# New keys rounded into high and low parts, and each attention score as two runs of three 320-column passes

**Trace summary.** How to read it: one execution, slowest core, us unless ns; L and a number is a source line. 1 busy time by engine, 2 the same in 40 slices (tenths; PEclk the granted TensorE clock), 3 DMA queues, 4 the chain that set the end, 5 groups by cost and what they waited for, 6 DMA issues and landing times. The chain is left out here.

```text
span 1392.6 us, 26967 instructions
## 1 busy us (share of the span) xinstructions
PE 1367.8 (98%) x7344; PEld 1152.4 (83%) x7344; DVE 962.3 (69%) x2053; ACT 861.2 (62%) x2198; POOL 636.3 (46%) x793
## 2 busy tenths in 40 slices
PE   7999999989999999999999999999999999999997
PEld 6888899977888888888888888888888888888885
DVE  5754466677667678776666787776667877666774
ACT  3432244467666667776666687766667777666664
POOL 3010200044555556555555566555556555555552
PEclk9999999999999999999999999999999999999999
DMA  6446225433222224232222334122223342222210
GB/s 222 136 130 185 80 79 180 163 129 103 54 54 54 54 68 130 86 85 55 55 56 56 86 113 116 53 56 56 56 56 115 97 119 54 55 56 56 56 52 16
DMA packets 128624, 121.20 MB, mean 87 GB/s; under 512 B 86849, under 2 KB 108482, under 8 KB 125426
## 3 DMA queue, kind: packets, MB, share of 16 engines
q1 hardware_dynamic: 119338, 81.55, 20.7%
q0 software_dynamic: 7984, 33.73, 7.6%
q10 hardware_dynamic: 1152, 4.19, 0.8%
HBM read 111.01 MB, written 13.50 MB: 89 GB/s over the span
## 5 line engine op out<-in xcount | busy, mean ns | idle before, releaser
L641 POOL TENSOR_SCALAR prob<-prob,rden 128x640 f32<-128x640 f32 x256 | 215.5, 847 | 241.1 <-DVE rden L1914 240.7
L1432 ACT CAST pt_h<-ps 128x512 fp32r<-128x512 f32 x320 | 184.4, 587 | 224.4 <-PE ps L1053 222.2
L1920 DVE TENSOR_TENSOR pt_l<-ps,pt_h 128x512 fp32r<-128x512 f32 x320 | 217.2, 688 | 129.5 <-ACT pt_h L1432 129.4
L1426 ACT ACTIVATE prob<-ps,negmax 128x640 f32<-128x640 f32 x256 | 205.9, 806 | 56.7 <-DVE negmax L1909 55.9
L1909 DVE CUSTOM_DVE_ANT_0 ps<-ps,mask,rs_q 128x640 f32<-128x640 f32 x256 | 225.9, 883 | 16.6 <-PE ps L1037 16.6
L1053 PE MATMUL ps<-ident,prob 128*128 128x128 f32 x1280 | 182.8, 273 | 1.0 <-POOL prob L641 1.0
L1053 PEld LDWEIGHTS ps<-ident,prob 128*128 128x128 f32 x1280 | 154.0, 141 | 27.0 <-POOL prob L641 1.9
L744 PE MATMUL ps<-w_h,x_hl 128*128 128x512 f32 x384 | 159.1, 414 | 0.2 <-DVE w_l L1839 0.2
L746 PE MATMUL ps<-w_h,x_hl 128*128 128x512 f32 x384 | 151.1, 393 | 0.0
L745 PE MATMUL ps<-w_l,x_hl 128*128 128x512 f32 x384 | 150.4, 392 | 0.0
L636 POOL TENSOR_TENSOR part_s<-q_raw,turn 128x512 f32<-128x512 f32 x62 | 80.0, 1290 | 109.8 <-ACT q_raw L1399 109.8
(11 more groups left out here) (273 smaller groups left out, 3217.4 us busy)
## 6 DMA issues: line engine op xcount, KB each, us to landing
kc<-in_k_cache SPq DMA_DIRECT2D x512, 32.0 KB, 1.7
vc<-in_v_cache SPq DMA_DIRECT2D x512, 32.0 KB, 1.8
x_hl<-x_scratch POOLq DMA_DIRECT2D x30, 512.0 KB, 3.8
w_raw<-in_w SPq DMA_DIRECT2D x8, 1024.0 KB, 4.9
turn<-turn_scratch SPq DMA_DIRECT2D x31, 256.0 KB, 2.7
w_raw<-in_wq POOLq DMA_DIRECT2D x6, 1024.0 KB, 6.1
w_raw<-in_wo POOLq DMA_DIRECT2D x6, 1024.0 KB, 5.6
w_gu<-in_w_gu SPq DMA_DIRECT2D x11, 512.0 KB, 3.8
```

Of the source, the lines that this page charges most:

```text
L641: pool.tensor_scalar(prob[s][:, h], prob[s][:, h], rden[:, s, h:h + 1], 1.0, ALU.mult, ALU.mult).then_inc(prob_ready, 1)
L1426: act_e.activation(prob[s][:, h], s_ps[:, h % 2, 0:KEYS], ACT.Exp, bias=negmax[:, s, h:h + 1], scale=-1.0, accum_out=den[:, s, h:h + 1]).t ...
L1432: act_e.copy(pt_h[(s + t) % 2][:], ps[:, PT[t % 2]]).then_inc(pt_high, 1)
L1920: dve.tensor_tensor(pt_l[x][:], ps[:, PT[t % 2]], pt_h[x][:].bitcast(F32), ALU.subtract).then_inc(pt_low, 1)
```

**Timings so far.**

| | before |
|---|---|
| median of 3 runs | 1394.19 us (1393.56 to 1394.42) |
| profiled execution, its own time | 1394.78 us |
| its span, first to last instruction | 1392.6 us |
| granted TensorE clock, mean | 0.999 of full speed |
| TensorE matmul busy (PE) | 1367.8 us, 98% |
| TensorE weight load busy (PEld) | 1152.4 us, 83% |
| VectorE (DVE) / ScalarE (ACT) / GpSimd (POOL) busy | 962.3 / 861.2 / 636.3 us |

**Task.**

```python
q = _rope(_rmsnorm(q, q_norm_w), pos)
k = _rope(_rmsnorm(k, k_norm_w), pos)
kc = k_cache[block_table].reshape(bsz, L, HK, D)      # L = 512
k_all = jnp.concatenate([kc, k], axis=1)              # 640 keys
scores = jnp.einsum('bqhd,bkhd->bhqk', q, k_all) * SCALE
scores = jnp.where(valid[:, None, None, :], scores, -1e+30)
probs = jax.nn.softmax(scores, axis=-1)
o = jnp.einsum('bhqk,bkhd->bqhd', probs, v_all)
return jnp.einsum('bse,de->bsd', o.reshape(bsz, seqlen, HQ * D), Wo)
```

**Change tried.** The high and low parts of the keys get 640 columns instead of 512. The 128 new keys of each head stay in one full-precision tile, `k_new`, from which ScalarE writes their high part (`high_new_k`) and GpSimd their low part (`low_new_k`) behind the cached columns. The full-precision copy of the queries (`q_t`, `copy_q`) is gone. A score is now six passes: three over the first 320 columns of keys, three over the other 320, each run in a PSUM bank of its own. Tiles move in SBUF to make room, and waits change accordingly.

```diff
--- before.py
+++ after.py
@@ -125,8 +125,9 @@
     ar = Region(r_arena, 38 * KB + 512)
     prob = [ar.take(f"prob{i}", [P, REP, KEYS]) for i in range(2)]
     o_h, o_l = (ar.take(f"o_{n}", [P, REP, T], F32R) for n in "hl")
-    q_t = [ar.take(f"q_t{i}", [P, REP, T]) for i in range(2)]
-    k_new = [ar.take(f"k_new{i}", [P, HB, T]) for i in range(2)]
+    v_l1 = ar.take("v_l1", [P, CACHED // P, DH], F32R)
+    k_new = ar.take("k_new", [P, HB, T])
+    ar.at += 3 * KB
     x_hl = [ar.take(f"x_hl{i}", [P, 2, KD, T], F32R) for i in range(2)]
     x_h, x_l = ([x_hl[i][:, n] for i in range(2)] for n in range(2))
     junk = ar.take("junk", [P, 2, DH], BF16)
@@ -149,8 +150,11 @@
     for n, tiles in (("h", vn_h), ("l", vn_l)):
         tiles.append(ov.take(f"vn_{n}1", [P, HB, DH], F32R))
     ov = Region(r_xb, 16 * KB)
-    k_h, k_l = ([ov.take(f"k_{n}{i}", [P, NPAGE, PAGE], F32R) for i in range(2)] for n in "hl")
-    v_h, v_l = ([ov.take(f"v_{n}{i}", [P, CACHED // P, DH], F32R) for i in range(2)] for n in "hl")
+    k_h, k_l = ([ov.take(f"k_{n}{i}", [P, KEYS], F32R) for i in range(2)] for n in "hl")
+    v_h = [ov.take(f"v_h{i}", [P, CACHED // P, DH], F32R) for i in range(2)]
+    v_l = [ov.take("v_l0", [P, CACHED // P, DH], F32R), v_l1]
+    kc_h, kc_l = ([k[:, 0:CACHED].rearrange("p (j t) -> p j t", t=PAGE) for k in tiles] for tiles in (k_h, k_l))
+    kn_h, kn_l = ([k[:, CACHED:KEYS] for k in tiles] for tiles in (k_h, k_l))
 
 
     xh = Region(r_acc, 16 * KB).take("xh", [P, PAIRS, KD, 2 * T], F32R)
@@ -269,7 +273,9 @@
 
     with ExitStack() as ctx:
         ps = ctx.enter_context(nc.psum_tensor("ps", [P, 8, 512], F32))
-        s_ps = ps[:, 0:4, :].rearrange("p (s b) n -> p s (b n)", s=2)
+        SPLIT_AT = KEYS // 2
+        S_FROM = 512 - SPLIT_AT
+        s_ps = ps[:, 0:4, :].rearrange("p (s b) n -> p s (b n)", s=2)[:, :, S_FROM:S_FROM + KEYS]
         PT, OB, PJ = (4, 5), 6, 7
         TD_TURNED = [ps[0:STACK, 2 * i, 384:384 + P] for i in range(2)]
 
@@ -326,7 +332,7 @@
         squared, ms_ready, rstd_ready = sem("squared"), sem("ms_ready"), sem("rstd_ready")
         k_raw_ready, q_raw_ready, k_read, k_roped, q_sine, q_roped = sem("k_raw_ready"), sem("q_raw_ready"), sem("k_read"), sem("k_roped"), sem("q_sine"), sem("q_roped")
         q_cosine, q_high = sem("q_cosine"), sem("q_high")
-        k_turned, k_taken, q_turned, q_taken = sem("k_turned"), sem("k_taken"), sem("q_turned"), sem("q_taken")
+        k_turned, k_high, k_taken, q_turned = sem("k_turned"), sem("k_high"), sem("k_taken"), sem("q_turned")
         scored, masked, exp_done, rden_ready, prob_ready = (
             sem("scored"), sem("masked"), sem("exp_done"), sem("rden_ready"), sem("prob_ready"))
         pt_full, pt_high, pt_low, pv_done = sem("pt_full"), sem("pt_high"), sem("pt_low"), sem("pv_done")
@@ -491,7 +497,7 @@
             def load_cache(m, par, keys=True, values=True):
 
                 if keys:
-                    wait(sp, kc_low, 2 * m - 2)
+                    wait(sp, kc_low, 4 * m - 5)
                 if values:
                     wait(sp, vc_low, 2 * m - 2)
                 b, k = m % NB, m // NB
@@ -645,7 +651,12 @@
 
                 pool.wait_ge(kc_high, 2 * m + s + 1)
                 wait(pool, scored, 8 * m + 4 * s - 4)
-                pool.tensor_tensor(k_l[s][:], kc[par][:, :, s, :], k_h[s][:].bitcast(F32), ALU.subtract).then_inc(kc_low, 1)
+                pool.tensor_tensor(kc_l[s], kc[par][:, :, s, :], kc_h[s].bitcast(F32), ALU.subtract).then_inc(kc_low, 1)
+
+            def low_new_k(m, s):
+                pool.wait_ge(k_high, HB * m + s + 1)
+                wait(pool, scored, 8 * m + 4 * s - 4)
+                pool.tensor_tensor(kn_l[s], k_new[:, s], kn_h[s].bitcast(F32), ALU.subtract).then_inc(kc_low, 1)
 
             def low_v(m, par, s):
                 pool.wait_ge(vc_high, 2 * m + s + 1)
@@ -665,8 +676,10 @@
             sine_q(0, 0, 0)
             low_k(0, 0, 0)
             rstd_q(0, 0)
+            low_new_k(0, 0)
             sine_q(0, 0, 1)
             low_k(0, 0, 1)
+            low_new_k(0, 1)
             low_v(0, 0, 0)
             rstd_q(0, 1)
             for h in range(REP):
@@ -699,6 +712,7 @@
                     scale_probs(j, 1, 1)
                 if k:
                     rstd_q(k[0], k[2])
+                    low_new_k(k[0], 0)
                 if v:
                     scale_probs(j, 1, 2)
                     scale_probs(j, 1, 3)
@@ -712,6 +726,8 @@
                 next_weights(phase, 0, 0, blk)
                 if v:
                     scale_probs(j, 0, 0)
+                if k:
+                    low_new_k(k[0], 1)
                 next_weights(phase, 0, 1, blk)
                 if k:
                     sine_q(*k)
@@ -1019,29 +1035,24 @@
 
                 if h == 0:
                     pe.wait_ge(q_low, j + 1)
-                    pe.wait_ge(kc_low, j + 1)
+                    pe.wait_ge(kc_low, 2 * j + 2)
                     if is_step(j, 0):
                         pe.wait_ge(td_low, NB)
                         pe.wait_ge(k_raw_ready, 2)
                         pe.wait_ge(vn_low, 2)
                 wait(pe, exp_done, 4 * j + h - 1)
-                slot = h % 2
-                to = s_ps[:, slot, 0:CACHED]
-                pe.matmul(to, q_h[s][:, h], k_h[s][:].rearrange("p j t -> p (j t)"), start=True, stop=False)
-                pe.matmul(to, q_h[s][:, h], k_l[s][:].rearrange("p j t -> p (j t)"), start=False, stop=False)
-                pe.matmul(to, q_l[s][:, h], k_h[s][:].rearrange("p j t -> p (j t)"), start=False, stop=True)
-                if h == 0:
-                    pe.wait_ge(q_taken, j + 1)
-                    if s == 0:
-                        pe.wait_ge(k_taken, m + 1)
-                pe.matmul(s_ps[:, slot, CACHED:KEYS], q_t[s][:, h], k_new[par][:, s], start=True, stop=True
-                          ).then_inc(scored, 1)
+                for half in range(2):
+                    cols = slice(half * SPLIT_AT, (half + 1) * SPLIT_AT)
+                    to = s_ps[:, h % 2, cols]
+                    pe.matmul(to, q_h[s][:, h], k_h[s][:, cols], start=True, stop=False)
+                    pe.matmul(to, q_h[s][:, h], k_l[s][:, cols], start=False, stop=False)
+                    mm = pe.matmul(to, q_l[s][:, h], k_h[s][:, cols], start=False, stop=True)
+                mm.then_inc(scored, 1)
 
             def turn_probs(i, s, t):
                 if t == 1:
                     queries = min(i + 2, GROUPS) if isinstance(i, int) else i + 2
                     pe.wait_ge(q_low, queries)
-                    pe.wait_ge(q_taken, queries)
                 else:
                     wait(pe, pt_low, KT * i + t - (t > 0))
                     if is_step(i, 0) and t == 0:
@@ -1402,20 +1413,20 @@
                 act_e.wait_ge(q_raw_ready, 2 * m + s + 1)
                 square(10 * m + 2 + 4 * s, q_raw, REP, ss_q[:, s])
 
-            def take_k(m, par):
+            def take_k(m):
                 act_e.wait_ge(k_turned, m + 1)
-                wait(act_e, scored, 8 * m - 8)
-                act_e.copy(k_new[par][:], ps[:, PJ, 0:HB * T]).then_inc(k_taken, 1)
+                wait(act_e, kc_low, 4 * m)
+                act_e.copy(k_new[:], ps[:, PJ, 0:HB * T]).then_inc(k_taken, 1)
+
+            def high_new_k(m, s):
+                act_e.wait_ge(k_taken, m + 1)
+                wait(act_e, scored, 8 * m + 4 * s - 4)
+                act_e.copy(kn_h[s], k_new[:, s]).then_inc(k_high, 1)
 
             def take_q(m, s):
                 act_e.wait_ge(q_turned, 2 * m + s + 1)
                 wait(act_e, scored, 8 * m + 4 * s - 4)
                 act_e.copy(q_h[s][:], ps[:, q_bank(m, s)]).then_inc(q_high, 1)
-
-            def copy_q(m, s):
-                act_e.wait_ge(q_turned, 2 * m + s + 1)
-                wait(act_e, scored, 8 * m + 4 * s - 4)
-                act_e.copy(q_t[s][:], ps[:, q_bank(m, s)]).then_inc(q_taken, 1)
 
             def exp_scores(j, s, h):
                 act_e.wait_ge(masked, 4 * j + h + 1)
@@ -1435,7 +1446,7 @@
 
                 act_e.wait_ge(k_loaded[par], 16 * NPAGE * (m // 2 + 1))
                 wait(act_e, scored, 8 * m + 4 * s - 4)
-                act_e.copy(k_h[s][:], kc[par][:, :, s, :]).then_inc(kc_high, 1)
+                act_e.copy(kc_h[s], kc[par][:, :, s, :]).then_inc(kc_high, 1)
 
             def high_v(m, par, s):
                 act_e.wait_ge(v_loaded[par], 16 * NPAGE * (m // 2 + 1))
@@ -1475,10 +1486,11 @@
             split_piece(W_Q[1], 0, 0)
             split_piece(W_Q[1], 1, 0)
             high_x2(NB - 1)
-            take_k(0, 0)
+            take_k(0)
+            high_new_k(0, 0)
+            high_new_k(0, 1)
             keep_x(NB - 2)
             take_q(0, 0)
-            copy_q(0, 0)
             store_x(NB - 2)
             take_v(1, 1)
             take_raw_k(1, 1)
@@ -1489,7 +1501,6 @@
             exp_scores(0, 0, 0)
             exp_scores(0, 0, 1)
             take_q(0, 1)
```

(11 more changed lines are left out.)

**Estimate beforehand.** TensorE was taken to bound the attention stage. From 1394.2 us, 14.7 us for 256 scores and 2 us for scores before transposes, 16.7 in all, came off: 1377.5 us, range 1371 to 1386.

**Effect.** The edit saved 0.59% of the run time.

The changed kernel took 1384.91 us, median of 4 runs (1384.24 to 1386.83); the kernel before, beside it, 1393.88 us (1392.58 to 1394.42). The ratio is 0.9941, with a 95% interval of 0.9928 to 0.9953: 0.6% faster, 9.0 us, where 16.7 us were forecast.

A forecast was written before the change was run, and what follows sets the result against it.

The forecast's parts named there:

- TensorE sets the pace: Attention stage: TensorE, busy 100.00 of 100 us, bounds it, as long as the new keys' parts come in time.
- The side work is covered: ScalarE swaps a 0.62 us copy for two casts; GpSimd's low part, about 0.4 us, fits its free time.
- The strongest way to slower: Late GpSimd subtraction, 0.5 us in each of 32 steps; weight loads hold short passes at 0.19 us: about 1465 us.
- The full-precision product costs 0.23 us with what it does to its follower: In each score, the product with 128 new keys takes 0.14 us and costs its follower 0.09; it goes.
- The price of a 320-column pass, from the price of 512 columns by columns alone: Score passes: 0.23 us for 512 columns gives 0.144 for 320; growth 0.172 us a score, gain 14.7 us over 256.
- 2 us more for the scores in front of transposes: Some 64 scores: product seems to stretch eight transposes to 0.79 us; up to 0.09 us more each, 2 us taken.
- The weight loads stay hidden: Score passes: short passes, each with its own weight load, cost by their columns; six of 320 take 0.86 us.
- The pair of 256-column products on which the forecast leaned: Two products starting 0.23 us apart as a pair, each with its own weight load; basis for pricing 320-column passes.
- the 0 to 6 us in front of transposes: Range of the extra gain in some 64 scores before transposes, up to 0.09 us each; 2 us taken.

The follow-up runs named there:

- second set: The changed kernel run again, not edited, against the kernel before: 1384.11 us, ratio 0.9932 (0.9915 to 0.9948).

**Why the prediction was right in direction and in range, but forecast nearly twice the gain.**

The forecast was 1377.5 us, 16.7 us less than before, with a range of 1371 to 1386. The kernel took 1384.91 us, 9.0 us less, and in a second set of runs 10.4 us less. The main cause of the gain is that a score's work on TensorE went from 0.91 us (three passes of 512 columns and one full-precision product of 128) to 0.875 us (six passes of 320). In two scores in a row this is 1.82 us before and 1.75 us after. Over all scores it makes 33.64 - 33.33 = 0.31 us a step (one sequence and one pair of key heads, eight scores), 9.9 us over 32 steps.

- **TensorE sets the pace: right.** Its rows are busy for 100.00 of the 100 us from 400 to 500 before and after. Doing the full-precision product of each score twice made the kernel 48.2 us longer, and leaving it out made it 44.3 us shorter.
- **The side work is covered: right.** ScalarE's casts and GpSimd's subtractions for the new keys, without the copy of the queries and with the scores in their old form, gave 1393.16 us against 1392.91. ScalarE lost 19 us of busy time there and GpSimd gained 28, and neither showed. The strongest way to slower that was named did not come: GpSimd's low part was ready 1.5 us ahead of its reader, and the short passes took 0.146 us and not 0.19.
- **The full-precision product costs 0.23 us with what it does to its follower: right in sum, wrong in its parts.** A second product in a row cost 0.22 us, and leaving the product out of a pair of scores saved 0.225 us each. It was read as 0.14 us and a cost of 0.09 us for its follower. There is no such cost: the row of its follower starts early. The Trainium skill, page "FP8 and Floating Point Precision", section "TensorE Precision Notes", says that true FP32 takes four passes through the array. Four times 128 columns at 2.4 GHz are an estimate of 0.213 us, and the trace agrees, with 0.22 to 0.225 us.
- **The price of a 320-column pass, from the price of 512 columns by columns alone: mis-sized.** The forecast scaled 0.23 us down to 0.144 us, and had 0.92 us a score before and 0.8625 after, a gain of 0.0575 us. Measured in pairs: 0.91 and 0.875, a gain of 0.035; 0.039 over all scores. A pass of 512 columns costs 0.228 us (2.74 us for twelve in a row before) and one of 320 costs 0.146. A straight line through these two has 0.43 ns for each column and 8 ns for each pass. By this line the 384 more columns of a score cost 0.165 us and its three more passes 0.024, together 0.19 where the forecast had 0.172. The line is worked out from two points; the kernels with shorter passes met another limit, so no run shows the 8 ns by itself. The Trainium skill, page "TensorE: Matmul & The Clock Gate", section "Back-to-back issue gap", gives for a matmul taken by itself columns over 2.4 GHz and 2.5 ns. That is an estimate of 0.136 us for 320 columns and 0.216 for 512; the measured 0.146 and 0.228 decide here. The gain was a difference of 0.06 between sums near 0.9, so errors of 0.01 in each took a third of it: 14.7 - 9.9 = 4.8 of the 7.7 us that were missing.
- **2 us more for the scores in front of transposes, because the product seemed to stretch the eight transposes behind it: wrong.** Eight transposes took 0.79 us behind a full-precision product, 0.80 behind short passes, and 0.79 with the product left out. Four take 0.35 to the start of the next row, but the pass behind them then takes 0.32 instead of 0.23, so four cost 0.44, and eight cost 0.79 + 0.09 = 0.88. Nothing was stretched, and these 2 us were not there to gain.
- **The weight loads stay hidden: right at 320 columns, and nearer the edge than the forecast said.** Passes of 212 to 216 columns, three runs of three instead of two, started 0.11 us apart, the pace of their loads, and the kernel took 1410.37 us. With runs of 512 and 128 columns, whose short passes cost 0.11 us as well, it took 1412.41 us. The pair of 256-column products on which the forecast leaned (0.115 us each) stands just above that floor. The Trainium skill, page "TensorE: Matmul & The Clock Gate", section "LDWEIGHTS (loading the stationary operand)", gives columns over 1.2 GHz for a load, an estimate of 0.107 us for 128; the trace agrees, with 0.11 us between the starts of loads.
- **What else is missing** is about 1 us and within the interval. In steps where weights are replaced the gain is 0.15 to 0.22 us and not 0.31 (34.09 to 33.94, 34.47 to 34.25). The idle time of the weight loads that wait for VectorE's rotated queries grew from 7.7 us to 8.9, and to 9.0 in the second set. In the even half TensorE waits for the output's low part before it projects: VectorE ends it at 699.36, and the projection starts at 699.42.

That the time fell into the range, 1.1 us from its upper end, is in part luck: the only spread worked out was the 0 to 6 us in front of transposes, and neither of the two errors was foreseen.

**What to carry to other kernels.**

When the gain is a small difference of large sums, read the price of each form over a long run of its own kind, and count a part for each pass that does not shrink with the columns: here about 8 ns, from 0.228 us at 512 columns and 0.146 us at 320. Keep every pass longer than a weight load (0.11 us here): six passes cut at 320 and 320 columns gained 9 us where six passes cut at 512 and 128 lost 19.5. Price a full-precision product by doubling it or by leaving it out of two in a row. Where one run must do, take the distance to the next-but-one start, less the price of the pass between; the row right behind starts too early.

**What the runs showed that was not expected.**

- Passes of 128, 212 and 216 columns all cost about 0.11 us. Nine passes over 1,920 columns cost 9 x 0.112 = 1.01 us where six cost 0.875: 25.5 us more over the kernel, forecast as 7 to 10.
- Taking 0.225 us of TensorE's work out of each score, 57.6 us in all, shortened the kernel by 44.3 us; adding 0.22 us lengthened it by 48.2 us. At 100% busy, TensorE's matmul rows hide waits, as their modelled ends overlap: with the product left out, the six passes before the key transposes took 1.53 us instead of 1.39 with no idle time shown. The rows of the weight loads show the waits. For VectorE's rotated queries they are 2.7 us with the product twice, 7.7 before the change, 8.9 after it, and 13.9 without the product. The shorter TensorE's work, the more it waits for VectorE.
- Of two profiled executions of the same changed kernel one waited 2.3 us for a low part and then ran at 1.2 GHz from 327 to 330 us; the other waited 1.0 us at most and stayed at 2.4 GHz there. Their spans are 1384.9 and 1382.2 us, a third of the change's gain apart.
